# A fused state-space and feed-forward kernel on eight cores: matrices that couple the scan, other powers, and a new order of the first two groups

## The chip, the cores and the metric

The kernel runs on the 8 cores of one Trainium2 chip. Each core computes its own part of the output and none waits for another. The time is device microseconds of the slowest core. The kernel before takes 218.87 us (median of three runs, 218.75 to 220.51).

Engines are named as the profile names them: PE (TensorE), DVE (VectorE), ACT (ScalarE), POOL (GpSimd), SP (the queue that issues most transfers).

## The reference, cut to what matters

```python
# x: (32, 128, 2048); 64 complex modes for each of 128 channels
Ct = Cc * (jnp.exp(dtA) - 1.0) / A
P = dtA[:, :, None] * jnp.arange(length, dtype=jnp.float32)
K = 2.0 * jnp.einsum('hn,hnl->hl', Ct, jnp.exp(P)).real
y = jnp.fft.irfft(uf * kf[None], n=n)[..., :Lq]      # u convolved with K
y = (y + u * D[:, None]) * mask[:, None, :]
# rows of y (2048 long), quantized per row; the weights are integers
gate_out = _quant_gemm(qg, sg, w_gate, s_wgate)      # 2048 -> 1024
up_out = _quant_gemm(qu, su, w_up, s_wup)            # 2048 -> 1024
inter = jnp.clip(jax.nn.silu(gate_out) * up_out, -10.0, 10.0)
out = _quant_gemm(qi, si, w_down, s_wdown)           # 1024 -> 2048
x = x + out
```

## The kernel before

Each core has 16 channels in four groups of four (`CPG`); a group makes one tile of 128 rows (4 channels by 32 batch entries) for the feed-forward part. The sequence of 2048 is cut into blocks of 128 and super-blocks of 256.

**Convolution of group g.** `low_part` and `high_part` split the input into two float16 halves (`u`). `within(g, c)` multiplies a Toeplitz table `tab_t` (loaded from `kpad` in memory, where the kernel K was stored) with the input. The rest goes through a state of 64 complex modes: `states(g)` multiplies table B (`tab_b`) with the input, `double(g, n)` rotates state n and adds it to the next (six steps, the scan; each goes PE, `high_states` on ACT, `low_states` on DVE, PE), and `from_states(g, c)` multiplies table C (`tab_c`) with the states. Table C is made of powers of the modes (`z_all`, `es`, the products `d_of`), split by `high_c` and `low_c`. Table B is table C transposed (`turn_b`, copied by `turned_b`); for this the coupling coefficient of a mode is a complex number whose square root lies in C. `y_rows` copies the result, `turn_y` transposes it.

**Feed-forward of group m.** `scaled` (DVE) masks and smooths, `largest` and `scale` find the row scale (`rs_ready`), `rounded_gate` (ACT) and `rounded_up` (POOL) round, `turn_q` (PE) transposes, `turned_q` (ACT) copies into `qT`. `gate_up(m, n)`, n from 0 to 3, is one 512-column quarter of gate (0, 1) and up (2, 3), 16 products each. `gate`, `up`, `inner`, `largest_inner`, `scale_inner` (DVE), `silu` (ACT) and `weighted` (POOL) make the hidden row; `rounded_inner`, `turn_inner`, `turned_inner` turn it; `down(m, n)` multiplies with w_down; `result(m, n)` (DVE) scales and adds x.

`spread` puts the scale rows, 18 of them, on all partitions: one float32 product each, and a copy on ACT.

**What sets the order.** Every engine's program is written out by hand, and each works strictly in its order. Semaphores count what is done. The groups overlap: while group i is convolved, group i-1 passes gate and up, and group i-2 passes down. Weights are loaded by POOL's queue in pieces of 1 MB: w_gate (`wg`) and w_up (`wu`) by `load_w`, w_down (`wd`) by `load_wd`. The room of w_down holds, until the second convolution is over, tables and inputs of group 1 and products of the first three groups. Inputs come through slots (`x_stage`, parts of `qT`). The order before around the change is, on PE, both first convolutions, `states(2)`, then `turn_q(0, 0)`, `turn_y(1)`, `gate_up(0, 0)`; on ACT, `high_part(2, 0..2)` and `high_c(2)` stand ahead of `y_rows(1, 0)`.

## Time and profile before

| | |
|---|---|
| median of three runs | 218.87 us |
| the profiled execution's own time | 219.75 us |
| its span on the slowest core (core 0) | 218.2 us |
| spans of the eight cores | 207.6 to 218.2 us |
| PE, DVE busy | 178.0, 142.7 us |
| ACT, POOL busy | 90.9, 103.7 us |
| moved by DMA | 28.10 MB, mean 129 GB/s |

Rows of the timeline give the start in us from the span's start, the time, the engine, the line of the code, what is written and read, and how many instructions a row merges; square brackets give how long the engine stood idle before it and what ended that.

### The profile page before, as it was taken

The numbers are of one execution on the slowest core, as the hardware profiler recorded it, in microseconds if no ns is written. First come the engines' busy times: TensorE is split into PE (matmuls) and PEld (weight loads), VectorE is DVE, ScalarE is ACT, GpSimd is POOL, SyncE is SP. The second block draws the span as 40 slices with busy tenths as digits, with TensorE's granted clock in tenths as the row PEclk, the third lists the DMA queues.
The fourth block names the chain that finished last, engine by engine and source line by source line (L and its number), as shares of the span: only waits on it lengthen the run. The fifth ranks groups of instructions, "written<-read, shape, count | busy, mean of one in ns | idle before, by whom it ended". The sixth has DMA issues, their size and how long they took to land.

```text
span 218.2 us, 3509 instructions; the slowest of 8 cores (207.6 to 218.2 us)
## 1 busy us (share of the span) xinstructions
PE 178.0 (82%) x1319; PEld 103.1 (47%) x1333; DVE 142.7 (65%) x308; ACT 90.9 (42%) x144; POOL 103.7 (48%) x127
## 2 busy tenths in 40 slices
PE   0089996776788716989988699999999999999990
PEld 0033423554547504855646447454764455444450
DVE  6999999993211691064989199924639966348652
ACT  2645434446444135845742836461460343340100
POOL 8899669971940027940387086260000052040771
PEclk9999999799999995899999999999999999999997
DMA  4999999995689997199997025980001398000265
GB/s 88 211 208 196 167 157 164 211 156 100 96 138 188 208 229 160 46 153 161 165 161 134 3 91 198 199 187 5 0 3 39 101 136 285 20 0 0 81 175 131
DMA packets 16742, 28.10 MB, mean 129 GB/s; under 512 B 1740, under 2 KB 6092, under 8 KB 16470
## 3 DMA queue, kind: packets, MB, share of 16 engines
q0 software_dynamic: 5312, 12.58, 37.2%
q1 hardware_dynamic: 11414, 15.29, 28.3%
q8 instruction: 11, 0.18, 0.4%
q14 instruction: 5, 0.04, 0.1%
HBM read 36.24 MB, written 4.22 MB: 185 GB/s over the span
## 4 chain that ended last, share of the span: by engine, by line
PE 48%; DVE 25%; DMA 15%; ACT 5%; issue 4%; SPq 2%; ACTq 0%; DVEq 0%
PE mm_ps L1564 12%; DMA qT<-x_conv 11%; PE y_ps L1564 10%; PE y_ps L1604 5%; PE mm_ps L1604 5%; DMA kpad<-q_gate 4%; PE s_ps L1604 3%; DVE wd L1152 3%; PE y_ps L1492 2%; PE tp_ps L1546 2%; PE y_ps L1505 2%; DVE xs L938 2%; DVE q_gate L1263 2%; PE s_ps L1469 2%; DVE lam L1179 1%
## 5 line engine op out<-in xcount | busy, mean ns | idle before, releaser
L1214 DVE TENSOR_TENSOR xs<-tp_ps,inv_gu 128x1024 f32<-128x1024 bf16 x16 | 18.7, 1218 | 23.4 <-PE tp_ps L1522 23.4
L1564 PE MATMUL y_ps<-wu,qT 128*128 128x512 bf16 x124 | 28.5, 379 | 0.2
L1564 PE MATMUL mm_ps<-wg,qT 128*128 128x512 bf16 x122 | 28.4, 379 | 0.3
L648 POOL TENSOR_SCALAR xs<-xs,rs 128x2048 f32<-128x2048 f32 x4 | 7.9, 1978 | 35.4 <-DVE rs L1230 35.4
L643 POOL TENSOR_TENSOR q_gate<-q_gate,sw_u 128x512 f32<-128x512 f32 x8 | 10.0, 1270 | 24.4 <-ACT q_gate L779 24.4
L513 POOL TENSOR_TENSOR u<-x_stage,u 128x512 f16<-128x512 f32 x8 | 9.5, 1196 | 24.3 <-ACT u L714 24.2
L1564 PEld LDWEIGHTS mm_ps<-wg,qT 128*128 128x128 bf16 x128 | 12.1, 98 | 13.2
L1221 DVE TENSOR_REDUCE amax<-xs 128x1 f32<-128x2048 f32 x8 | 18.2, 2278 | 0.1
L1564 PEld LDWEIGHTS y_ps<-wu,qT 128*128 128x128 bf16 x128 | 11.9, 98 | 12.8
L1619 PE MATMUL tp_ps<-wd,pick 10*128 10x512 f32 x8 | 7.4, 1072 | 11.5 <-DMA wd<-s_down 11.5
L1164 DVE SCALAR_TENSOR_TENSOR xst<-s_ps,sign,xst 128x128 f16<-128x128 f32 x21 | 7.2, 344 | 14.2 <-ACT xst L747 14.2
L755 ACT ACTIVATE y<-y_ps 128x512 bf16<-128x512 f32 x16 | 9.3, 596 | 15.4 <-PE y_ps L1505 15.3
L747 ACT ACTIVATE xst<-s_ps,sign 128x128 f16<-128x128 f32 x21 | 7.7, 366 | 15.7 <-PE s_ps L1469 11.0
L772 ACT ACTIVATE qT<-tp_ps 128x1024 bf16<-128x1024 int16 x12 | 11.6, 1017 | 4.5 <-PE tp_ps L1546 4.5
L761 ACT ACTIVATE xs<-xs,rs 128x2048 f32<-128x2048 f32 x4 | 8.0, 1994 | 9.8 <-DVE rs L1230 9.8
L1604 PE MATMUL mm_ps<-wd,tab_t 128*128 128x512 bf16 (+1 forms) x54 | 11.6, 363 | 0.1
L1469 PEld LDWEIGHTS s_ps<-xst,lam 128*128 128x128 f16 x216 | 7.4, 96 | 8.6 <-issue 7.1
L1492 PE MATMUL y_ps<-u,tab_t 128*128 128x512 f16 x36 | 9.7, 379 | 2.1 <-DVE xs L1250 1.1
L1250 DVE SCALAR_TENSOR_TENSOR xs<-y_ps,sc,q_gate 128x512 bf16<-128x512 f32 x8 | 6.0, 748 | 7.8 <-PE y_ps L1564 7.8
L1604 PE MATMUL y_ps<-wd,tab_t 128*128 128x512 bf16 x47 | 11.0, 379 | 0.1
L714 ACT ACTIVATE u<-x_stage 128x512 f16<-128x512 f32 x8 | 5.0, 640 | 13.5 <-DMA x_stage<-x_conv 13.4
L1469 PE MATMUL s_ps<-xst,lam 128*128 128x32 f16 x216 | 8.2, 176 | 2.5 <-DVE xst L1164 2.5
(262 smaller groups left out, 400.4 us busy)
## 6 DMA issues: line engine op xcount, KB each, us to landing
wg<-w_gate POOLq DMA_DIRECT2D x4, 1024.0 KB, 22.5
wu<-w_up POOLq DMA_DIRECT2D x4, 1024.0 KB, 30.3
wd<-w_down POOLq DMA_DIRECT2D x4, 1024.0 KB, 18.3
x_stage<-x_conv SPq DMA_DIRECT2D x10, 256.0 KB, 6.8
inv_gu<-x_tok SPq DMA_DIRECT2D x2, 1024.0 KB, 10.7
out<-inv_gu SPq DMA_DIRECT2D x7, 256.0 KB, 3.2
qT<-x_conv SPq DMA_DIRECT2D x6, 256.0 KB, 7.9
tab_t<-kpad SPq DMA_DIRECT2D x3, 512.0 KB, 6.9
```

The costliest lines, as they stand in the source:

```text
L513: pool.tensor_tensor(out=u_of[g][:, c, 1, :], in0=x_slots[slot_of(n)], in1=u_of[g][:, c, 0, :], op=ALU.subtract).then_inc(u_lo, 1)
L643: pool.tensor_tensor(out=gate, in0=gate, in1=sw_u[:, part], op=ALU.mult).then_inc(weighed, 1)
L648: pool.tensor_scalar(xs[:, 1, :], xs[:, 1, :], rs[:, 1:2], ROUND, ALU.mult, ALU.add).then_inc(t_ready[1], 1)
L755: act.activation(y[:, :, c, :], y_ps[:, c % 2, :].rearrange("p (i b) -> p i b", b=B), ACT.Copy, scale=1.0 / KSCALE).then_inc(y_ready, 1)
L761: act.activation(xs[:, 0, :], xs[:, 0, :], ACT.Copy, scale=rs[:, 0:1], bias=ROUND).then_inc(t_ready[0], 1)
L772: act.activation(qT[:, n // 2, 8 * (n % 2):8 * (n % 2) + 8, :].rearrange("p k t -> p (k t)"), qT_ps[i][n].bitcast(I16), ACT.Copy).then_inc ...
L1214: last = dve.tensor_tensor(out=xs[:, g, part], in0=tp_ps[:, half, :], in1=inv_gu[:, g, part], op=ALU.mult)
L1221: dve.tensor_reduce(amax[:, g:g + 1], xs[:, g, :], axis=AX.X, op=ALU.max, apply_absolute_value=True).then_inc(amax_ready, 1)
L1469: last = pe.matmul(s_of[g][:, c, B * n + B:B * n + 2 * B], lam_of[g][:, w, c, :, :].rearrange("p f n -> p (f n)"), xst_of[g][:, v, c, B * ...
L1492: pe.matmul(y_ps[:, s, :], tab_t_g[:, c, w, 0:P], u[:, c, v, :], start=(w == 0 and v == 0), stop=False, skip_group_check=True)
L1564: last = pe.matmul(gu_ps[n], qT[:, g, k, :], w[:, k, 512 * half:512 * half + 512], start=(k == 0), stop=(k == NB - 1))
L1604: last = pe.matmul(dn_ps[m][n][:, 0:width], qiT_of[m % 2][:, k, :], wd[:, k, first:first + width], start=(k == 0), stop=(k == KIN - 1))
```

## The change

- The powers are 16 by 16 (`NC_E`, `NC_F`) where they were 32 by 8. POOL makes all of `es` by four doublings; DVE makes `z_all`.
- The square root goes. Table C is the plain powers. `coupling(g)` makes diagonal blocks of the coupling numbers (`m_of`, in the room of the states), and `turn_b` is now a product of table C with them, three terms for each 128 columns in place of two transpositions. The result is float32, so ACT's `high_b` and DVE's new `low_b` split it.
- `kpad` holds the high and low half side by side, so that one store and longer pieces carry them. Table 1 (`tab_t1`) goes to `d_last`, and `qT` is free for inputs: nine slots in place of four (`SLOT`).
- `low_part` of groups 0 and 1 moves from POOL to DVE. The product of table 2 (`make_d(2)`) on POOL waits for the second group's rotation.
- PE: `within` of group 0 stands between the steps of the first scan. `gate_up(0, 0)` and `gate_up(0, 1)` stand amid the second scan, and write to `s_ps`. The last two convolutions of group 1 and `states(2)` stand behind them, ahead of the up quarters.
- `hidden(0)`: up of group 0 is written over the gate's room.

```diff
-LOG_C, NC_E = 5, 32
-LOG_F, NC_F = 3, SUPER // NC_E
+LOG_C, NC_E = 4, 16
+LOG_F, NC_F = 4, SUPER // NC_E
...
 
             room = xs[:, 0, :]
+            if m == 0:
+                return (hg_room, qi_room, qi_room)
             return (hg_room, room[:, 0:INNER // 2].bitcast(BF16), qi_room)
...
+        m_of = [x.rearrange("p v c k -> p (v c k)")[:, 0:2 * CPG * 2 * MODES].rearrange("p (v c f n) -> p v c f n", v=2, c=CPG, f=2)
+                for x in xst_of]
...
+        x_slots += [qT[:, g, QH * n:QH * n + QH, :].rearrange("p a b -> p (a b)").bitcast(F32) for g in (1, 0) for n in range(2)]
+        x_slots += [inv_gu[:, 1, QUARTER * n:QUARTER * n + QUARTER] for n in range(2)]
+        rows_room = early(2 * 512, F32)
+        x_slots += [rows_room]
+        SLOT = (0, 1, 2, 3, 4, 5, 6, 7, 0, 1, 8, 0, 1, 0, 1, 0)
 
         def slot_before(n):
...
-        gu_ps = MM + YY
+        gu_ps = [SS + YY] + [MM + YY] * (GROUPS - 1)
...
-            for v in range(2):
-                sp.dma_start(kp[:, v, PAD:KROW].rearrange("h (a c) -> a h c", c=NC_E),
-                             k_st[0:NC_F, v, :, :]).then_inc(k_out, 16)
-            sp.wait_ge(k_out, 32)
+            sp.dma_start(kp[:, PAD:KROW, :].rearrange("h (a c) v -> a h (c v)", c=NC_E),
+                         k_st.rearrange("p h c v -> p h (c v)")).then_inc(k_out, 16)
+            sp.wait_ge(k_out, 16)
             sp.wait_ge(zero_out, 16)
 
             load_t(0)
             load_t(1)
-            for c in range(CPG):
+            for c in range(CPG - 1):
                 load_x(2, c)
 
             sp.wait_ge(conv_done, CPG)
             load_t(2)
+            load_x(2, CPG - 1)
             residual(0, 0)
...
+            def coupling(g):
+
+                if room_before[g] is not None:
+                    pool.wait_ge(conv_done, CPG * (room_before[g] + 1))
+                for v in range(2):
+                    pool.tensor_tensor(
+                        out=m_of[g][:, v, :, :, :].rearrange("p c f n -> p (c f) n"),
+                        in0=i64[:, :].unsqueeze(1).to_broadcast([P, 2 * CPG, MODES]),
+                        in1=g16[:, v, CPG * g:CPG * g + CPG, :].rearrange("p c f -> p (c f)").unsqueeze(2)
+                        .to_broadcast([P, 2 * CPG, MODES]), op=ALU.mult).then_inc(m_ready, 1)
...
+            pool.wait_ge(tt_in[0], 16)
+            load_w(0, 12)
+            load_w(1, 0)
+            pool.wait_ge(c1_lo, 2)
+            load_w(1, 4)
+            pool.wait_ge(g16_ready, 1)
+            pool.wait_ge(lam16_ready, 1)
+            pool.wait_ge(lam_ready[1], 2)
+            make_d(2)
             load_w(1, 8)
             load_w(1, 12)
-            make_d(2)
             low_part(2, 0)
-            low_c(2)
             low_part(2, 1)
             low_part(2, 2)
+            low_c(2)
+            coupling(2)
+            rounded_up(0)
             low_part(2, 3)
             rotation(2)
-
             pool.wait_ge(conv_done, 2 * CPG)
-            pool.wait_ge(c_lo, 2)
-            pool.wait_ge(spread_done, ROWS)
+            pool.wait_ge(c_lo, 1)
+            pool.wait_ge(u_lo, 3 * CPG)
             load_wd(0)
             load_wd(2)
-            rounded_up(0)
             load_wd(4)
             load_wd(6)
             weighted(0, 0)
             weighted(0, 1)
             rounded_up(1)
             make_d(3)
+            coupling(3)
+            low_c(3)
             low_part(3, 0)
             low_part(3, 1)
-            low_c(3)
             low_part(3, 2)
             low_part(3, 3)
...
-                    act.wait_ge(bT_done, 2 * g + n + 1)
-                    act.activation(tab_b[:, 2 * n:2 * n + 2, :, :].rearrange("p a b c -> p (a b c)"),
-                                   turn_16[g][:, 1024 * n:1024 * n + 1024], ACT.Copy).then_inc(tb_ready, 1)
+            def high_b(g, n):
+                act.wait_ge(bT_done, 2 * g + n + 1)
+                act.activation(tab_b[:, 2 * n:2 * n + 2, 0, :], b_ps[g][:, 2 * n:2 * n + 2, :], ACT.Copy).then_inc(tb_hi, 1)
 
             def high_states(g, n):
                 a, b = n, n + 1
...
-            spread(2)
-            y_rows(0, 0)
+            high_c(2)
+            high_part(2, 2)
             high_states(1, 4)
-            y_rows(0, 1)
+            high_part(2, 3)
+            silu(0, 0)
             high_states(1, 5)
-            y_rows(0, 2)
+            turned_q(0, 1)
             high_states(1, 6)
-            y_rows(0, 3)
-            high_part(2, 0)
-            high_part(2, 1)
-            high_part(2, 2)
-            high_c(2)
+            silu(0, 1)
             y_rows(1, 0)
             y_rows(1, 1)
-            high_part(2, 3)
+            high_b(2, 0)
+            high_b(2, 1)
             y_rows(1, 2)
-            turned_b(2)
             y_rows(1, 3)
...
                 turned_inner(i - 2)
                 if more:
+                    high_c(i + 1)
                     high_part(i + 1, 0)
                     high_part(i + 1, 1)
-                    high_c(i + 1)
                     high_part(i + 1, 2)
-                    turned_b(i + 1)
+                    high_b(i + 1, 0)
+                    high_b(i + 1, 1)
                     high_part(i + 1, 3)
                     high_states(i + 1, 0)
...
+            def low_b(g, n):
+                hs = slice(2 * n, 2 * n + 2)
+                dve.wait_ge(tb_hi, 2 * g + n + 1)
+                dve.tensor_tensor(out=tab_b[:, hs, 1, :], in0=b_ps[g][:, hs, :], in1=tab_b[:, hs, 0, :],
+                                  op=ALU.subtract).then_inc(tb_ready, 1)
...
-            low_states(0, 1)
-            dve.wait_ge(id_ready, 1)
-            dve.wait_ge(lam16_ready, 1)
-            rotation(1)
-            low_states(0, 2)
-            low_states(0, 3)
-            low_states(0, 4)
+            scaled(0, 0)
             low_states(1, 0)
-            low_states(0, 5)
+            largest(0, 0)
+            scale(0, 0)
             low_states(1, 1)
-            low_states(0, 6)
+            scaled(0, 1)
             low_states(1, 2)
+            largest(0, 1)
+            scale(0, 1)
             low_states(1, 3)
             low_states(1, 4)
+            gate(0, 0)
             low_states(1, 5)
             low_states(1, 6)
-            scaled(0, 0)
-            largest(0, 0)
-            scale(0, 0)
-            scaled(0, 1)
-            largest(0, 1)
-            scale(0, 1)
+            gate(0, 1)
+            low_b(2, 0)
+            low_b(2, 1)
 
             dve.wait_ge(qT_done, 2)
             scaled(1, 0)
             low_states(2, 0)
             largest(1, 0)
+            low_states(2, 1)
             scale(1, 0)
-            low_states(2, 1)
+            up(0, 0)
             low_states(2, 2)
 
             dve.wait_ge(qT_done, 4)
             scaled(1, 1)
             low_states(2, 3)
-            gate(0, 0)
-            gate(0, 1)
+            inner(0, 0)
             low_states(2, 4)
             largest(1, 1)
             scale(1, 1)
             low_states(2, 5)
-            up(0, 0)
-            inner(0, 0)
-            low_states(2, 6)
             up(0, 1)
             largest_inner(0, 0)
+            low_states(2, 6)
             inner(0, 1)
             largest_inner(0, 1)
             for i in range(2, GROUPS):
@@ -1367,6 +1397,8 @@
                 scale(i, 0)
                 result(i - 2, 2)
                 if more:
+                    low_b(i + 1, 0)
+                    low_b(i + 1, 1)
                     low_states(i + 1, 0)
...
-            def turn_b(g):
-
-                if g > 0:
-                    pe.wait_ge(c_lo, g)
+            def turn_b(g, first=0, end=CPG):
+
+                if first == 0:
+                    pe.wait_ge(m_ready, 2 * g + 2)
+                if g == 0 and first == 0:
+
+                    pe.wait_ge(spread_out, 6)
                 if g == 1:
 
-                    pe.wait_ge(k_lo, 1)
+                    pe.wait_ge(c1_lo, 2)
+                    pe.wait_ge(tb_ready, 2)
+                if g > 1:
+                    pe.wait_ge(c_lo, g - 1)
                 if g == 2:
 
                     pe.wait_ge(x_lo[1], STATES)
                 if g == 3:
 
                     pe.wait_ge(x_lo[0], 2 * STATES)
-                for c in range(CPG):
+                for c in range(first, end):
                     if g == 0 and c % 2 == 0:
                         pe.wait_ge(c0_lo, c // 2 + 1)
-                    for w in range(2):
-                        for odd in range(2):
-                            at = SUPER * (2 * c + w) + P * odd
-                            last = pe.transpose(turn_16[g][:, at:at + P], tab_c_of[g][:, c, w, P * (1 - odd):P * (1 - odd) + P],
-                                                ident16[:, :])
+                    for odd in range(2):
+                        for w, v in PARTS:
+                            last = pe.matmul(b_ps[g][:, c, P * odd:P * odd + P],
+                                             tab_c_of[g][:, c, w, P * (1 - odd):P * (1 - odd) + P],
+                                             m_of[g][:, v, c, :, :].rearrange("p f n -> p (f n)"),
...
-                    if step is not None and k == NB // 2 - 1:
-
-                        double(m + 2, step)
+                    if k in steps:
+
+                        double(*steps[k])
...
             states(0)
+            double(0, 0)
+            spread(10, 11)
+            double(0, 1)
+            spread(11, 12)
+            double(0, 2)
             spread(12, 13)
-            double(0, 0)
+            double(0, 3)
+            within(0, 0)
+            double(0, 4)
+            within(0, 1)
+            double(0, 5)
+            spread(13, 14)
+            from_states(0, 0)
+            from_states(0, 1)
             turn_b(1)
-            double(0, 1)
-            spread(13, 14)
-            double(0, 2)
+            within(0, 2)
+            from_states(0, 2)
+            within(0, 3)
+            from_states(0, 3)
+            spread(14, 15)
+            turn_y(0)
             states(1)
-            double(0, 3)
-            spread(14, 15)
-            double(0, 4)
+            spread(15, 16)
             double(1, 0)
-            double(0, 5)
-            spread(15, 16)
+            spread(16, 18)
+            within(1, 0)
             double(1, 1)
-            within(0, 0)
+            within(1, 1)
+            turn_q(0, 0)
             double(1, 2)
-            spread(16, SPREADS)
-            within(0, 1)
-            from_states(0, 0)
-            double(1, 3)
-            from_states(0, 1)
-            double(1, 4)
-            convolve(0, 2)
-            double(1, 5)
-            convolve(0, 3)
-            turn_y(0)
-            convolve(1, 0)
-            convolve(1, 1)
+            gate_up(0, 0, {3: (1, 3), 11: (1, 4)})
+            turn_q(0, 1)
+            gate_up(0, 1, {7: (1, 5)})
+            from_states(1, 0)
+            from_states(1, 1)
+            turn_b(2)
             convolve(1, 2)
-            turn_b(2)
             convolve(1, 3)
             states(2)
-            turn_q(0, 0)
             turn_y(1)
-            gate_up(0, 0, 0)
-            turn_q(0, 1)
-            gate_up(0, 1, 1)
-            double(2, 2)
-            gate_up(0, 2, 3)
+            gate_up(0, 2, {7: (2, 0), 14: (2, 1)})
+            gate_up(0, 3, {5: (2, 2), 13: (2, 3)})
+            turn_q(1, 0)
             double(2, 4)
-            turn_q(1, 0)
-            gate_up(0, 3, 5)
+            double(2, 5)
```

On PE, at the first products with w_gate (`wg`), the order before was this (`mm_ps<-ident,xs` is `turn_q(0, 0)`, `tp_ps<-ident,y` is `turn_y(1)`, `y_ps<-ident,xs` is `turn_q(0, 1)`, `s_ps<-u,tab_b` is `states(2)`):

```order
L1457 MATMUL s_ps<-u,tab_b 128x224 x24
L1546 MATMUL mm_ps<-ident,xs 128x128 x16
L1522 MATMUL tp_ps<-ident,y 128x128 x16
L1564 MATMUL mm_ps<-wg,qT 128x512 x8
L1469 MATMUL s_ps<-xst,lam 128x32 x12
L1564 MATMUL mm_ps<-wg,qT 128x512 x8
L1546 MATMUL y_ps<-ident,xs 128x128 x16
```

In the changed kernel PE has at that place (`mm_ps<-wd` are steps of the second scan, `tp_ps<-ident,xs` is `turn_q`, `y_ps<-wd` is `from_states(1, *)`):

```order
L1583 MATMUL tp_ps<-ident,xs 128x128 x16
L1512 MATMUL mm_ps<-wd 128x32 x12
L1606 MATMUL s_ps<-wg,qT 128x512 x4
L1512 MATMUL mm_ps<-wd 128x32 x12
L1606 MATMUL s_ps<-wg,qT 128x512 x8
L1512 MATMUL mm_ps<-wd 128x32 x12
L1606 MATMUL s_ps<-wg,qT 128x512 x4
L1583 MATMUL tp_ps<-ident,xs 128x128 x16
L1606 MATMUL s_ps<-wg,qT 128x512 x8
L1512 MATMUL mm_ps<-wd 128x32 x12
L1606 MATMUL s_ps<-wg,qT 128x512 x8
L1548 MATMUL y_ps<-wd 128x7x32 x12
```

`turn_q(0, 1)` now stands between the two gate quarters, and the second scan's steps lie inside them.

On POOL, between the inputs of group 2 and the loads of w_down, the order before was this (`tab_c` is `low_c(2)`, `lam` is `rotation(2)`, `xs<-xs,rs` is `rounded_up(0)`):

```order
L513 TENSOR_TENSOR u<-x_stage,u 128x512 [waits u_hi]
L633 TENSOR_TENSOR tab_c<-wd,tab_c 128x4x256 [waits c_hi]
L625 TENSOR_TENSOR lam<-i,lam 128x512 [waits step_done0,lam16_ready]
L625 TENSOR_TENSOR lam<-i,lam 128x512
L485 DMA wd<-w_down 128x2x2048 [waits spread_done,c_lo,conv_done]
L485 DMA wd<-w_down 128x2x2048
L648 TENSOR_SCALAR xs<-xs,rs 128x2048 [waits rs_ready]
```

In the changed kernel it is this (`xst<-i,g` is `coupling(2)`, the row that reads `wd` into `u` is `low_part(2, 2)`):

```order
L535 TENSOR_TENSOR u<-wd,u 128x512 [waits u_hi]
L626 TENSOR_TENSOR tab_c<-wd,tab_c 128x4x256 [waits c_hi]
L587 TENSOR_TENSOR xst<-i,g 128x512 [waits conv_done]
L587 TENSOR_TENSOR xst<-i,g 128x512
L641 TENSOR_SCALAR xs<-xs,rs 128x2048 [waits rs_ready]
L535 TENSOR_TENSOR u<-x_stage,u 128x512 [waits u_hi]
L618 TENSOR_TENSOR lam<-i,lam 128x512 [waits step_done0,lam16_ready]
L618 TENSOR_TENSOR lam<-i,lam 128x512
L504 DMA wd<-w_down 128x2x2048 [waits u_lo,c_lo,conv_done]
```

The rounding stands ahead of the last input, the rotation and all four loads, and behind the coupling blocks.

On DVE, in the pass of group 2 with the down results of group 0, the changed kernel has (`tab_b<-s_ps` are the two `low_b(3, *)`, `xst` is `low_states(3, 0)`; before, `xst` followed `z_all` directly):

```order
L1258 TENSOR_REDUCE amax<-xs 128x1 [waits xs_ready]
L1264 TENSOR_SCALAR sc<-amax 128x1 [waits amax_ready]
L1267 RECIPROCAL rs<-sc 128x1 [waits sc_ready]
L1333 SCALAR_TENSOR_TENSOR y_ps<-y_ps,sc_i,sw_d 128x512 [waits dn_done]
L1343 TENSOR_TENSOR z_room<-y_ps,z_room 128x512 [waits xo_in2,o_scaled]
L1137 TENSOR_TENSOR tab_b<-s_ps,tab_b 128x2x256 [waits tb_hi] x2
L1129 SCALAR_TENSOR_TENSOR xst<-s_ps,sign,xst 128x4x32 [waits x_hi1]
```

Two operations were added there, between a result and the first state of group 3.

## Rows read from the trace of the kernel before

**Rows 1.** The page: PE's busy time and share of the span.

```profile
PE 178.0 (82%) x1319; PEld 103.1 (47%) x1333; DVE 142.7 (65%) x308; ACT 90.9 (42%) x144; POOL 103.7 (48%) x127
```

**Rows 2.** The chain in order of time: start, us, what.

```profile
57.88 23.42 DMA qT<-x_conv
```

**Rows 3.** Timeline of PE: start, us, engine, line, operation, idle before.

```profile
39.17 0.62 PE L1438 MATMUL mm_ps<-ident,tab_c 128*128 128x128 f16 x8 [2.75 <-DVE tab_c L1158]
...
40.91 4.14 PE L1457 MATMUL s_ps<-u,tab_b 128*128 128x224 f16 x24
...
72.06 1.07 PE L1522 MATMUL tp_ps<-ident,y 128*128 128x128 bf16 x16 [0.69 <-ACT y L755]
...
83.52 1.44 PE L1492 MATMUL y_ps<-wd,qT 128*128 128x512 f16 x3 [6.44 <-ACT y L755]
...
90.05 2.46 PE L1457 MATMUL s_ps<-u,tab_b 128*128 128x224 f16 x24
...
93.77 1.06 PE L1522 MATMUL tp_ps<-ident,y 128*128 128x128 bf16 x16
94.90 1.67 PE L1564 MATMUL mm_ps<-wg,qT 128*128 128x512 bf16 x7
...
99.27 1.06 PE L1546 MATMUL y_ps<-ident,xs 128*128 128x128 bf16 x16
...
124.75 1.07 PE L1522 MATMUL tp_ps<-ident,y 128*128 128x128 bf16 x16 [2.16 <-ACT y L755]
...
133.56 2.49 PE L1457 MATMUL s_ps<-u,tab_b 128*128 128x224 f16 x24
```

**Rows 4.** Busy time and granted clock (PEclk) of short stretches.

```profile
41.00:42.00 1.00, 1.00 (x7) 0.81 (x8) 1.00 (x2) 1.00 (x2) 1.00 (x2) 0.50 1.02 229
...
82.00:83.50 1.50, 0.00 (x0) 0.01 (x1) 0.69 (x3) 1.50 (x3) 0.53 (x1) 0.50 0.86 118
...
88.00:89.00 1.00, 1.00 (x7) 0.59 (x6) 0.00 (x0) 1.00 (x2) 1.00 (x2) 0.61 0.26 98
```

**Rows 5.** Timeline of POOL.

```profile
21.39 0.33 POOL L560 TENSOR_TENSOR xs<-xs 128x64 f32<-128x64 f32 x1
...
77.16 1.15 POOL L513 TENSOR_TENSOR u<-x_stage,u 128x512 f16<-128x512 f32 x1 [14.75 <-ACT u L714]
82.97 2.12 POOL L633 TENSOR_TENSOR tab_c<-wd,tab_c 128x1024 f16<-128x1024 f32 x1 [4.65 <-ACT tab_c L730]
...
88.38 2.04 POOL L625 TENSOR_TENSOR lam<-i,lam 128x512 f16<-128x512 f16 x2
...
92.03 1.99 POOL L648 TENSOR_SCALAR xs<-xs,rs 128x2048 f32<-128x2048 f32 x1
```

**Rows 6.** Two lines of DVE: duration of one in ns, least, median, most.

```profile
L1171 DVE TENSOR_TENSOR wd<-wd x1: 1419/1419/1419, 32.6 to 32.6; 128x512 f32<-128x512 f32 x1
...
L1263 DVE TENSOR_TENSOR q_gate<-xs,inv_i x8: 691/692/2793, 112.5 to 199.9; 128x512 f32<-128x512 bf16 x8
```

**Rows 7.** Timeline of DVE.

```profile
46.02 0.33 DVE L1164 SCALAR_TENSOR_TENSOR xst<-s_ps,sign,xst 128x128 f16<-128x128 f32 x1
...
59.42 0.35 DVE L1164 SCALAR_TENSOR_TENSOR xst<-s_ps,sign,xst 128x128 f16<-128x128 f32 x1
...
94.49 2.35 DVE L1214 TENSOR_TENSOR xs<-tp_ps,inv_gu 128x1024 f32<-128x1024 bf16 x2 [11.73 <-PE tp_ps L1522]
...
120.55 0.16 DVE L1282 RECIPROCAL rs_i<-sc_i 128x1 f32<-128x1 f32 x1
```

**Rows 8.** Timeline of ACT.

```profile
81.31 0.63 ACT L714 ACTIVATE u<-qT 128x512 f16<-128x512 f32 x1 [1.32 <-DMA qT<-x_conv]
81.85 1.04 ACT L730 ACTIVATE tab_c<-wd 128x1024 f16<-128x1024 f32 x1
```

**Rows 9.** Landing of the w_down loads; one stretch's DMA share and GB/s.

```profile
DMA to landing us min/median/max: 11.0/18.3/24.9
...
95.00:100.00 5.00, 4.33 (x41) 2.32 (x41) 4.86 (x7) 1.17 (x4) 0.42 (x1) 1.00 1.06 175
```

630 lines of the change are left out of this document (323 added, 307 removed).

## Prediction

> **What bounds the kernel now.** Three views, in this order. The page: TensorE (PE) is busy 82% of the span, and its slices fall in the middle of it [rows 1]. The chain of waits in order of time says why: from 57.9 us it is one transfer of 23.4 us, the inputs of the third channel group, then two operations of ScalarE [rows 2]. ScalarE takes its work in order, so `y_rows(1, 0)` stood behind that input, and TensorE stood idle 6.4 us; its granted clock fell from full to half in that wait [rows 3, 4]. From `gate_up(0, 0)` at 94.9 us on TensorE has hardly a hole, so the time is: when that part starts, plus TensorE's work, plus new holes. The change tries to bring the part forward; so I follow it in the changed order from milestone to milestone. Times of "after" are worked out here; times of "before" are rows.
>
> **Start to first scan.** The square roots and the coefficient steps behind them go; POOL grows four doublings of three products and one sum, where three doublings of four and two ended at 21.7 us, and it starts some 1 us sooner (its index masks moved behind). That leaves the end at about 21.5 us [rows 5]. VectorE (DVE) then has, ahead of `low_states(0, 0)`: 6 products and sums of the first table, 8 more two-operand operations of 512 elements (2 `low_c`, 4 `low_part`, 2 `low_b`), 3 of 256, 2 for the rotation, 2 masks, some small ones. What does one of 512 cost? Beside a working POOL these took 1.4 to 2.8 us, alone 0.69 us [rows 6]. POOL now waits for a table load, so I take 0.69: (6 + 8 + 2) x 0.69 + 3 x 0.35 + 2 x 0.74 + 0.75 = 14.3, so 35.8 us against 46.0 [rows 7]. At the other end of the range (1.4 each) it would be 11 us later, and nothing below would be gained.
>
> **First scan.** Six steps took 13.4 us before [rows 7]. They hold as many row spreads and more VectorE work now; I keep 13.4. Last step done at 49.5. Behind it TensorE has four `from_states` (2.35), `turn_b(1)`, now 24 products of 128 columns (1.35, where 16 transposes took 0.9), two `within` (2.0), a spread (1.0): `turn_y(0)` at 56.1, against 72.1 [rows 3]. All of this is 16 us ahead.
>
> **Second scan.** `states(1)` ends at 59.5. ScalarE then wants a spread that TensorE runs only behind it, an input copy and `high_states(1, 0)`; VectorE, in order, stands there till 62.0. `largest` 2.3, `scale` 0.3, a state 0.35, `scaled(0, 1)` 2.4: 67.7. `turn_q(0, 0)` 0.9, its copy 1.0: `gate_up(0, 0)` at 69.4 against 94.9, 25.5 us ahead. Its 16 products with two steps of the scan, and a wait for `low_states(1, 3)`, end at 74.3.
>
> **The new wait.** Next in TensorE's order is `turn_q(0, 1)`, which needs `rounded_up(0)` of POOL. POOL has `low_part(2, 2)`, `low_c(2)`, `coupling(2)` ahead of it, and the first of them needs `high_part(2, 2)`, which ScalarE does behind `turned_q(0, 0)`, `high_states(1, 3)` and `high_c(2)`. From the copies' end at 70.3: 0.35 + 1.05 + 0.6 on ScalarE, then 1.15 + 2.1 + 2.05 + 2.0 on POOL [rows 5, 8] = 79.5. TensorE stands 5.1 us; queued behind are `gate_up(0, 1)`, which does not need that transposition, the whole second convolution and `states(2)`. Before, this transposition was at 99.3 [rows 3], so 19.8 us are still in hand.
>
> But what then lies ahead of `turn_y(1)` was done before it in the old order: turn 0.9, `gate_up(0, 1)` 3.8, `from_states` 1.2, `turn_b(2)` 1.35, two convolutions 3.2, `states(2)` 2.5 = 12.9, so 92.4. The clock: the granted clock stood at half from 82.0 to about 88.6 with a wait from 77.1 to 83.5, that is from about 5 us into the wait to about 5 us after its end; a shorter one at 36.4 also was followed by half clock at 41 [rows 3, 4]. A wait of 5.1 us is nearest to the first. 5.1 us of work at half rate cost 2.5: `turn_y(1)` at 95.0 against 93.8, and the 20 us are gone. Without the fall it is 92.4.
>
> TensorE: Matmul & The Clock Gate of the Trainium skill, section HAM oscillation, says that an engine kept waiting between bursts falls back to its slow clock and pays again in each next burst. The trace agrees at 82.0 (0.50 granted). By that rule a second wait, below, would pay as well: 1.7 us more, 220.0 in place of 218.3.
>
> **VectorE's train.** From `scaled(1, 0)` to `scale_inner(0)` VectorE took 94.5 to 120.7 = 26.2 us [rows 7]. The work that now lies in it: 2 x 2.36 + 2 x 2.28 + 7 x 0.3 + `up` 1.5 + `inner` (0.3 + 0.69 with POOL idle, 0.3 + 2.8 beside `make_d(3)`) + the inner maxima 1.55 + scales 1.0 = 19.5, with handovers 19.9. `gate(0, *)` moved ahead, and the waits of the old order (2.9 and 1.0 us) are filled. TensorE's own idle time there (about 4 us, as `double(2, 4)` and `double(2, 5)` stand with nothing between) is inside this. Behind it ScalarE's rounding, copies and `y_rows` as before, 120.7 to 124.75 = 4.1 us [rows 3, 7]: `turn_y(2)` at 95.5 + 24.0 = 119.5 against 124.75: 5.3 us ahead.
>
> **The second new wait.** For group 3 the low half of the coupled table is no longer in one copy of ScalarE: `low_b(3, 0)`, `low_b(3, 1)` stand on VectorE behind `result(0, 2)`, and `states(3)` waits for both. VectorE's order from `turn_y(2)`: 0.7, `scaled` 4.6, two results 2.85, `largest` and `scale` 2.65, `result(0, 2)` 1.4, two `low_b` 1.4 = 13.6. Before, `states(3)` began 8.8 after `turn_y(2)` [rows 3]. TensorE (9.3 with the longer `turn_b(3)`) stands 4.3 us. So `states(3)` ends at 119.5 + 13.6 + 2.45 = 135.5; before 133.56 + 2.49 = 136.05 [rows 3]. Its input is no later: `low_part(3, 3)` I put at `turn_y(2)` + 12. The clock: 4.3 us lie below the 5.1 of the sum's fall; I count nothing, and 1.7 (`states` took 4.14 at half clock, 2.46 at full [rows 3]) is the upper bound. What follows is the old order with TensorE full.
>
> **Sum.** -0.55 us on the profiled execution's own 219.75 (span 218.2) gives 219.2. The median of the runs is 218.87, 0.88 below that execution, so 218.3. The loads kept off the chain: w_down may be overwritten from the end of the second convolution (about 92) and is wanted at `turn_y(2)` + 1.1 = 120.6, 28.6 us. Before, its first issue was at 90.5, and the four landed up to 24.9 us after theirs, so by about 118.5 [rows 9]: 28 us. The cover is thin, but the result of the first product is wanted by VectorE only 2.5 us later, so up to some 3 us are free.
>
> **Rivals.** (1) Faster: the POOL chain does not hold TensorE, because ScalarE's or POOL's pieces fall into earlier waits or the first stretch runs ahead less than the second. For it: each piece alone is short. Against: they are in one order, each waiting on the last. Then the 5.1 and the 2.5 us of clock are back: 210.7. (2) Faster by less: the wait stands but the clock doesn't fall: 215.8. For it: waits of 2.1 us at 122.6 left the clock at full [rows 3]. (3) Slower: w_down lands later. With the two pairs in one piece and w_up's last 2 MB, two tables and inputs issued from 55 us on, the queues may still be busy at 92. It decides from 31.6 us after the first issue on; at a rate of 130 GB/s in place of 175 [rows 9] the 4 MB take 8 us longer, 5 us beyond the free part: 223.3. Against: w_up's last issue is at about 60. (4) The early stretch yields less because VectorE meets POOL or DMA after all. Each us passes through to the end; from 3 on it is slower: about 222. (5) The change doesn't do what it says for the matrices: no, 24 products replace 16 transposes in the order, at 0.45 us per group, counted.
>
> **How the numbers follow.** Forecast (no change that counts) 0.41; rivals 1 and 2 together 0.37, of that the first 0.17; rivals 3 and 4 0.22. A measurement of this kernel tells about 1% from nothing, 2.2 us. So faster 0.37, same 0.41, slower 0.22. The forecast's own range is 216.5 to 221.0. The wide one reaches half way and more into the faster case and to the third rival: 211.8 to 222.8.
>
> **What would show it.** In the profile after: the first `low_states` near 36 us; no chain piece of 23 us on an input; `gate_up(0, 0)` near 69; a wait of about 5 us of TensorE ahead of `turn_q(0, 1)`, released by POOL, and a granted clock of 0.5 behind it; `turn_y(1)` near 95; VectorE 20 us from `scaled(1, 0)` to `scale_inner(0)`; a wait of about 4 us ahead of `states(3)`, released by VectorE's `low_b`. If `gate_up(0, 0)` is later than 73, the early terms are wrong; if the first wait is under 2 us, the forecast is too high.

## The result, and the profile after

The changed kernel takes 222.9 us (median of four runs, 222.33 to 223.53) beside 218.8 us for the kernel before: ratio 1.017, 95% interval 1.009 to 1.024. Repeated on another chip it took 222.76 us, ratio 1.022 (1.016 to 1.029). So it is slower, since the interval lies above 1; whether by as much as 2% these runs leave open. It lies 4.6 us above the prediction. The profiled execution took 222.61 us. (The ratios, and the medians in the tables below, are of executions in which neither half of the chip was disturbed; the four kernels b0 to b3 have no ratio, as the kernel before was disturbed in nearly all executions beside them, and are compared with each other.)

From the page of the changed kernel, PE's busy time, the chain that ended last, and two groups of PE:

```profile
PE 185.1 (84%) x1362; PEld 105.5 (48%) x1362; DVE 139.0 (63%) x293; ACT 90.9 (41%) x169; POOL 84.7 (38%) x106
...
DMA wd<-w_down 13%; PE mm_ps L1606 9%; PE y_ps L1606 9%; PE mm_ps L1646 6%; PE y_ps L1535 4%; PE s_ps L1606 3%; PE y_ps L1548 3%; PE y_ps L1646 3%; PE s_ps L1646 3%; PE tp_ps L1583 3%; PE tp_ps L1670 3%; PE mm_ps L1475 3%; PE y_ps L1538 2%; PE s_ps L1670 2%; PE s_ps L1512 2%
...
L1646 PE MATMUL mm_ps<-wd,tab_t 128*128 128x512 bf16 (+1 forms) x56 | 14.9, 426 | 3.0 <-DMA wd<-w_down 3.0
...
L1583 PE MATMUL tp_ps<-ident,xs 128*128 128x128 bf16 x128 | 9.3, 230 | 4.9 <-issue 4.9
```

PE is busy 7 us longer than in [rows 1], though it has only 43 products more: a part of it ran at half clock, as the timeline shows. The chain no longer has the input of 23.4 us of [rows 2]; in its place stands the load of w_down. The timeline of PE, slowest core:

```profile
70.56 1.02 PE L1606 MATMUL s_ps<-wg,qT 128*128 128x512 bf16 x4 [0.47 <-ACT qT L764]
...
80.41 1.87 PE L1583 MATMUL tp_ps<-ident,xs 128*128 128x128 bf16 x16 [4.94 <-issue]
82.08 3.12 PE L1606 MATMUL s_ps<-wg,qT 128*128 128x512 bf16 x8
...
94.95 1.06 PE L1565 MATMUL tp_ps<-ident,y 128*128 128x128 bf16 x16
...
119.00 1.07 PE L1565 MATMUL tp_ps<-ident,y 128*128 128x128 bf16 x16 [1.50 <-ACT y L741]
123.08 6.50 PE L1646 MATMUL mm_ps<-wd,tab_t 128*128 128x512 bf16 x16 [3.01 <-DMA wd<-w_down]
...
136.31 2.47 PE L1500 MATMUL s_ps<-u,tab_b 128*128 128x224 f16 x24 [1.94 <-DVE tab_b L1137]
```

Granted clock of the two stretches with slow products (the third number from the end: 1.00 is full, 0.50 half; behind it the busy share of the DMA engines and GB/s):

```profile
80.40:85.00 4.60, 4.59 (x24) 2.75 (x25) 0.00 (x0) 1.94 (x2) 3.03 (x3) 0.55 1.10 202
...
123.10:129.60 6.50, 6.50 (x17) 2.36 (x18) 2.69 (x4) 0.63 (x1) 3.36 (x3) 0.55 0.55 92
```

Up to 119.0 the milestones are the predicted ones within 1.2 us: `gate_up(0, 0)` 70.6 (69.4), `turn_q(0, 1)` 80.4 behind a wait of 4.9 (79.5, 5.1), `turn_y(1)` 94.95 (95.0), `turn_y(2)` 119.0 (119.5). Against [rows 3] this is 24 us ahead, then 1.2 behind, then 5.8 ahead. What fails is the piece from `turn_y(2)` to the end of `states(3)`: 19.8 us where 16.05 were predicted and [rows 3] show 11.3. Ahead of `down(0, 0)` PE waits 3.0 us for w_down, and the 16 products behind it take 6.50 us where the same 16 take 3.62 at full clock. VectorE passes this on: in the same stretch it stands 2.37 and 1.42 us for products of w_down, together 3.8 us, about as much as the piece is longer than predicted, and `low_b(3)` comes behind both:

```profile
126.71 0.76 DVE L1333 SCALAR_TENSOR_TENSOR mm_ps<-mm_ps,sc_i,sw_d 128x512 f32<-128x512 f32 x1 [2.37 <-PE mm_ps L1646]
...
129.62 0.76 DVE L1333 SCALAR_TENSOR_TENSOR mm_ps<-mm_ps,sc_i,sw_d 128x512 f32<-128x512 f32 x1 [1.42 <-PE mm_ps L1646]
...
134.98 1.28 DVE L1137 TENSOR_TENSOR tab_b<-s_ps,tab_b 128x512 f16<-128x512 f32 x2
```

The scale on DVE (`rs`); POOL, ahead of the first wait (`low_part(2, 2)`, `low_c(2)`, `coupling(2)`, `rounded_up(0)`), and the issue of w_down:

```profile
71.35 0.16 DVE L1267 RECIPROCAL rs<-sc 128x1 f32<-128x1 f32 x1
...
73.12 1.16 POOL L535 TENSOR_TENSOR u<-wd,u 128x512 f16<-128x512 f32 x1 [10.04 <-ACT u L702]
74.24 2.12 POOL L626 TENSOR_TENSOR tab_c<-wd,tab_c 128x1024 f16<-128x1024 f32 x1
76.32 2.04 POOL L587 TENSOR_TENSOR xst<-i,g 128x512 f16<-128x512 f16 x2
78.35 1.97 POOL L641 TENSOR_SCALAR xs<-xs,rs 128x2048 f32<-128x2048 f32 x1
...
93.12 2.93 POOL L504 DMA_DIRECT2D wd<-w_down  x4 [9.68 <-PE y_ps L1548]
```

The rounding needs only a scale that VectorE had ready at 71.5; it stands behind 5 us of work that nobody waits for yet. PE's wait, which the profile puts down to "issue", ends at 80.4, where the rounding is done (78.35 + 1.97). w_down is issued at 93.1 and in at 123.1: 30.0 us, where the prediction had 28.

One more reading, of all cores. Spans and mean clock, before:

```profile
core 0: 218.2 us, clock 0.969
core 1: 217.2 us, clock 0.964
core 2: 215.9 us, clock 0.974
core 3: 208.5 us, clock 0.986
core 4: 207.6 us, clock 0.977
core 5: 214.8 us, clock 0.982
core 6: 209.8 us, clock 0.981
core 7: 212.9 us, clock 0.973
```

After, they are 216.6 to 220.8 with clocks of 0.938 to 0.953. Before, PE's idle time of [rows 3] ahead of `within(1, 2)` is 6.4, 5.7, 4.6 and 2.6 us on cores 0, 1, 2 and 7; core 5 has 1.0 there, and lost 5.2 us to tables from `kpad` that landed late; cores 3, 4 and 6 have none of it. So the late inputs of [rows 2] fall on some cores and not on others, and in this execution the slowest core is one that they fell on. The change takes that off every core and puts its own waits on every core: each of the three cores without late transfers is 9 to 12 us worse, the slowest core of each execution 2.6.

### The profile page after: what moved, and what is told of

Read it like the earlier page. It is cut to its first block, busy times and chain, and to the rows that moved or that the text cites. A ratio compares the mean times of both kernels' runs of the same rounds, so it can differ in the third digit from the quotient of the medians.

```text
span 220.8 us, 3576 instructions; the slowest of 8 cores (216.6 to 220.8 us)
## 1 busy us (share of the span) xinstructions
PE 185.1 (84%) x1362; PEld 105.5 (48%) x1362; DVE 139.0 (63%) x293; ACT 90.9 (41%) x169; POOL 84.7 (38%) x106
## 4 chain that ended last, share of the span: by engine, by line
PE 59%; DVE 17%; DMA 13%; issue 4%; ACT 3%; POOL 1%; DVEq 0%; POOLq 0%; ACTq 0%
DMA wd<-w_down 13%; PE mm_ps L1606 9%; PE y_ps L1606 9%; PE mm_ps L1646 6%; PE y_ps L1535 4%; PE s_ps L1606 3%; PE y_ps L1548 3%; PE y_ps L1646 3%; PE s_ps L1646 3%; PE tp_ps L1583 3%; PE tp_ps L1670 3%; PE mm_ps L1475 3%; PE y_ps L1538 2%; PE s_ps L1670 2%; PE s_ps L1512 2%
## 5 line engine op out<-in xcount | busy, mean ns | idle before, releaser
L1606 PE MATMUL y_ps<-wu,qT 128*128 128x512 bf16 x128 | 29.4, 379 | 0.0
L1606 PE MATMUL mm_ps<-wg,qT 128*128 128x512 bf16 x96 | 21.5, 379 | 0.0
L764 ACT ACTIVATE qT<-tp_ps 128x1024 bf16<-128x1024 int16 x16 | 15.4, 1018 | 8.9 <-PE tp_ps L1583 8.9
L1646 PE MATMUL mm_ps<-wd,tab_t 128*128 128x512 bf16 (+1 forms) x56 | 14.9, 426 | 3.0 <-DMA wd<-w_down 3.0
L1606 PEld LDWEIGHTS mm_ps<-wg,qT 128*128 128x128 bf16 x96 | 9.2, 98 | 10.4
L1583 PE MATMUL tp_ps<-ident,xs 128*128 128x128 bf16 x128 | 9.3, 230 | 4.9 <-issue 4.9
L1583 PEld LDWEIGHTS tp_ps<-ident,xs 128*128 128x128 bf16 x128 | 8.3, 103 | 6.3 <-issue 5.4
L501 POOL DMA_DIRECT2D wg<-w_gate x4 | 3.4, 853 | 20.6 <-DMA tab_t<-kpad 20.0
L535 POOL TENSOR_TENSOR u<-x_stage,u 128x512 f16<-128x512 f32 x7 | 8.1, 1159 | 7.9 <-ACT u L702 7.9
L1646 PEld LDWEIGHTS mm_ps<-wd,tab_t 128*128 128x128 bf16 x56 | 6.0, 110 | 10.4 <-issue 3.8
## 6 DMA issues: line engine op xcount, KB each, us to landing
wg<-w_gate POOLq DMA_DIRECT2D x4, 1024.0 KB, 17.4
wd<-w_down POOLq DMA_DIRECT2D x4, 1024.0 KB, 20.2
```

The costliest lines, as they stand in the source:

```text
L535: pool.tensor_tensor(out=u_of[g][:, c, 1, :], in0=x_slots[SLOT[n]], in1=u_of[g][:, c, 0, :], op=ALU.subtract).then_inc(u_lo, 1)
L764: act.activation(qT[:, n // 2, 8 * (n % 2):8 * (n % 2) + 8, :].rearrange("p k t -> p (k t)"), qT_ps[n].bitcast(I16), ACT.Copy).then_inc(qT ...
L1583: last = pe.transpose(qT_ps[n][:, P * k:P * k + P], q_of[g][:, P * blk:P * blk + P], ident[:, :])
L1606: last = pe.matmul(gu_ps[m][n], qT[:, g, k, :], w[:, k, 512 * half:512 * half + 512], start=(k == 0), stop=(k == NB - 1))
L1646: last = pe.matmul(dn_ps[m][n][:, 0:width], qiT_of[m % 2][:, k, :], wd[:, k, first:first + width], start=(k == 0), stop=(k == KIN - 1))
```

## The experiments

Seventeen kernels were run. For each the tables give two numbers from the PE timeline, as the median over its eight cores: the start of `turn_y(2)`, and from there to the end of `states(3)` ("stage"). Before: 119.9 and 12.1 (8.8 + 2.5 on the slowest core). Changed kernel: 119.0 and 18.9; repeated, 118.6 and 18.5.

### One delay at a time, and both

> The changed kernel once more, unedited, beside the kernel before on the same chip, as the yardstick for the three kernels beside it. Its ratio was 1.017 with an interval of 1.009 to 1.024, so some 222.5 us are expected, with the TensorE waiting about 3 us for w_down ahead of down(0,0), sixteen down products at half clock behind it, and 4.9 us ahead of turn_q(0,1). All theories agree here. Theory 1: the late landing of w_down (123.1 us, against 120.0 for the TensorE) and the half clock behind it are the loss. Theory 2: the chain of GpSimd ahead of rounded_up(0), which holds turn_q(0,1) until 80.3, is the loss. Theory 3: the term that decides is low_b(3), which the VectorE runs behind result(0,2), so that states(3) starts late whatever w_down does.

`a1`: three of the eight blocks of w_down early.

```diff
             rounded_up(0)
+            pool.wait_ge(c_lo, 1)
+            pool.wait_ge(u_lo, 11)
+            load_wd_one(5)
+            load_wd(6)
             low_part(2, 3)
...
             load_wd(0)
             load_wd(2)
-            load_wd(4)
-            load_wd(6)
+            load_wd_one(4)
```

> Blocks 5, 6 and 7 of w_down (three of eight, whose room the second group no longer needs after low_c(2) and low_part(2,2)) are loaded some 12 us earlier, at about 80 us; blocks 0 to 4 stay behind the second convolution. The load of five blocks, at the 30.0 us for eight, takes about 19 us and lands near 112. Theory 1: the wait of 3.0 us ahead of down(0,0) and the half clock behind it (6.5 us for 16 products against 3.45) go, states(3) starts near 133.1 (low_b, as predicted) instead of 136.3, and the kernel takes about 219.7 us, 3 less than the changed kernel. Theory 2: no more than 1 us is gained, since turn_q(0,1) stays at 80.4. Theory 3: the wait goes, but states(3) stays near 136 behind the VectorE, under 1 us gained.

`a2`: the rounding first.

```diff
             low_part(2, 1)
+            rounded_up(0)
             low_part(2, 2)
             low_c(2)
             coupling(2)
-            rounded_up(0)
```

> GpSimd runs rounded_up(0) ahead of low_part(2,2), low_c(2) and coupling(2): its scale is there at 71.5, so turn_q(0,1) can start near 75.4 instead of 80.4, right behind gate_up(0,0), and at full clock (transposes 1.0 for 1.87, eight products 1.9 for 3.12). The second convolution then ends 7 us earlier, at about 87.7, and w_down is issued there and lands near 116. Theory 2: the kernel takes about 216 us, 7 less. Theory 1: the load moves with the convolution that releases it, and so does all that stands between, so the wait ahead of down(0,0) stays near 3 us; the gain is that of the TensorE ahead of the load, so also some 5 to 7 us, but the wait and the half clock behind it are still seen. If the middle train of the VectorE does not move with it, 2 to 3 us.

> Both edits: rounded_up(0) first, and three blocks of w_down early. Theories 1 and 2 together: the two gains add, 7 + 3, so about 213 us, and no wait for w_down. Theory 3: the second of them is not seen, about 216.

| | us | ratio (95%) | `turn_y(2)` | stage |
|---|---|---|---|---|
| a0, changed kernel | 222.76 | 1.022 (1.016 to 1.029) | 118.6 | 18.5 |
| a1, w_down early | 223.44 | 1.026 (1.018 to 1.034) | 118.1 | 19.1 |
| a2, rounding first | 216.18 | 0.992 (0.988 to 0.996) | 112.0 | 18.5 |
| a12, both | 217.23 | 1.001 (0.996 to 1.006) | 112.1 | 18.8 |

Theory 2 is shown: 6.6 us where 7 were priced, and `turn_y(2)` and the end move by the same 6.6; that one line of order turns a loss into a gain of 0.4 to 1.2%. Theory 1 in its simple form falls: with w_down in time on all cores, nothing is won (a1). PE of a1, slowest core, and DVE in the same stretch:

```profile
122.42 3.62 PE L1652 MATMUL mm_ps<-wd,tab_t 128*128 128x512 bf16 x16
...
137.35 4.55 PE L1506 MATMUL s_ps<-u,tab_b 128*128 128x224 f16 x24 [6.53 <-DVE tab_b L1143]
```

```profile
132.14 0.74 DVE L1339 SCALAR_TENSOR_TENSOR y_ps<-y_ps,sc_i,sw_d 128x512 f32<-128x512 f32 x1
135.41 0.69 DVE L1349 TENSOR_TENSOR z_room<-y_ps,z_room 128x512 f32<-128x512 f32 x1 [2.53 <-DMA z_room<-x_tok]
136.02 1.28 DVE L1143 TENSOR_TENSOR tab_b<-s_ps,tab_b 128x512 f16<-128x512 f32 x2
```

The 16 products run at full clock, but now PE waits 6.5 us ahead of `states(3)`, and those products take 4.55 us for 2.47. `low_b(3)` is late because `result(0, 2)`, ahead of it in VectorE's order, waits for its residual. SyncE issues that behind inputs (3, 2) and (3, 3), and these wait for GpSimd. In a12 w_up came late as well, by 1.8 to 3.9 us on four cores.

### The delay behind the delay, and its clock

`b0`, and `b1` together with the early w_down:

```diff
-            for c in range(CPG):
-                load_x(3, c)
+            load_x(3, 0)
+            load_x(3, 1)
             residual(0, 2)
             residual(0, 3)
+            load_x(3, 2)
+            load_x(3, 3)
```

> The changed kernel, with the residual pieces (0,2) and (0,3) issued on SyncE ahead of the inputs (3,2) and (3,3) instead of behind them. In the run with w_down early, result(0,2) waited 2.53 us for its residual, which SyncE held back behind the input (3,3), and that in turn waited for GpSimd's low_part(3,1). Theory 4: behind w_down stands a second delay of the same length, this residual, and either alone hides the other. Then here, with w_down still late, the sum stays at 222.5 us (within 1 us of the changed kernel). If the residual is what decides alone, it is 2 us less; if it plays no part, this run and the next show no gain.

> Both: three blocks of w_down early, and the residual pieces ahead of the inputs (3,2) and (3,3). Theory 4: low_b(3) runs 2.5 us earlier than with w_down alone, the idle time ahead of states(3) falls from 6.5 us to about 4, states(3) starts 2.5 us earlier, and the kernel takes 220 to 221 us, 2 to 3 less than the changed kernel, where each edit alone gives nothing. Where inputs (3,2) and (3,3) now come later for it, states(3) waits for them instead and the gain is under 1 us.

`b3` puts 22 unused products in front of `turn_q(0, 1)`:

> The changed kernel with 22 products of 512 columns, whose result nobody reads, put into the 4.9 us in which the TensorE waits for rounded_up(0), so that it comes to turn_q(0,1) busy. It asks what the half clock behind that wait costs by itself. If the clock follows that idle time, the 16 transposes take 1.06 instead of 1.87 us and the eight products 1.89 instead of 3.1, all behind them starts 2.0 us earlier, w_down with it, and the kernel takes about 220.5 us. If the clock is not the idle time's, nothing changes but the busy time.

`c3`, w_down issued later, `e2`, ten unused products ahead of `down(0, 0)`:

> The changed kernel, with the four loads of w_down issued behind weighted(0,0) and (0,1) on GpSimd instead of ahead of them, some 5.5 us later (98.6 for 93.1). Taking this wait away gave nothing by itself, so it asks the other side. If w_down is level with the other delays (theories 1 and 4), each us of it is paid in full: the wait ahead of down(0,0) grows from 3 to 8.5 us and the kernel takes 228 us. If there were room behind it (theory 3), under 2 us are paid.

> The changed kernel itself with the ten products, whose result nobody reads, ahead of down(0,0), and nothing else: it splits the loss at w_down into the wait and the half clock. The wait ends when w_down lands, so it stays (2.3 us of it filled, under 1 us idle); if the half clock is what is left to win, 16 products take 3.63 for 6.5 us, states(3) starts 2.9 us earlier, and the kernel takes 220 us instead of 222.8, though the residual that result(0,2) waits for comes no sooner and may hold the gain to 1.5 us.

| | us | ratio (95%) | `turn_y(2)` | stage |
|---|---|---|---|---|
| b0, residual first | 223.3 | | 117.7 | 18.3 |
| b1, residual first, w_down early | 220.8 | | 119.2 | 17.4 |
| b3, products in the first wait | 221.7 | | 117.4 | 18.9 |
| c3, w_down later | 224.3 | 1.022 (1.015 to 1.029) | 118.6 | 20.2 |
| e2, products in the wait for w_down | 220.6 | 1.004 (1.000 to 1.008) | 118.9 | 16.6 |

Theory 4 is borne out: the residual alone gives nothing (b0, 223.3, beside 222.8 of the changed kernel on another chip), w_down alone nothing (a1, 223.4), both together 2.5 us (b1 beside b0). In b1 `states(3)` starts 13.3 us after `turn_y(2)` on every core, the prediction's 13.6; but it starts behind a 4.0 us wait and then takes 4.0 us, at a granted clock of 0.60 (core 3):

```profile
133.28 3.99 PE L1508 MATMUL s_ps<-u,tab_b 128*128 128x224 f16 x24 [4.03 <-DVE tab_b L1145]
```

c3 was mis-sized by me: the two `weighted` took 2.5 us, not 5.5, so the load came 2.5 us later. The wait of PE on its two slowest cores was 5.2 and 5.6 us for 3.0, and the stage 1.7 us longer than in a0. In the time this is not clear: 224.3 for 222.8 us, but the ratios of c3 and a0 are both 1.022. So 228 us did not come; w_down later is paid in the stage, in part.

e2 answers what is paid at w_down. Core 6, the same one as above:

```profile
119.51 1.07 PE L1565 MATMUL tp_ps<-ident,y 128*128 128x128 bf16 x16 [1.51 <-ACT y L741]
120.48 2.33 PE L1748 MATMUL mm_ps<-wg,ident 128*128 128x512 bf16 x10
123.67 3.63 PE L1646 MATMUL mm_ps<-wd,tab_t 128*128 128x512 bf16 x16 [0.85 <-DMA wd<-w_down]
...
134.03 2.47 PE L1500 MATMUL s_ps<-u,tab_b 128*128 128x224 f16 x24 [1.94 <-DVE tab_b L1137]
```

w_down lands no sooner, PE merely works while it waits, the clock behind it is full (1.00 from 123.1 to 129.6), and the stage of this core is 2.8 us shorter: all of the half clock. As the median over the cores it is 1.9 to 2.3 us, since in the changed kernel not every core has the half clock there. VectorE's two waits for these products shrink from 3.8 to 1.0 us:

```profile
125.61 0.76 DVE L1333 SCALAR_TENSOR_TENSOR mm_ps<-mm_ps,sc_i,sw_d 128x512 f32<-128x512 f32 x1 [0.75 <-PE mm_ps L1646]
...
127.33 0.76 DVE L1333 SCALAR_TENSOR_TENSOR mm_ps<-mm_ps,sc_i,sw_d 128x512 f32<-128x512 f32 x1 [0.24 <-PE mm_ps L1646]
```

The time is 2.2 us below a0's, 220.6 where 220 was expected, and the ratio falls from 1.02 to 1.004. So the wait as such was nearly hidden, as the prediction said ("up to some 3 us are free"): some 1 us of it is paid. What was not hidden is the clock behind it.

The length of a wait alone does not say what follows. In the kernel before, PE waits 2.2 us ahead of `turn_y(2)` on all eight cores; on four the 16 products behind it run at full clock (core 4), on four they take 5.1 to 5.3 us (core 1). The prediction had read core 0, a full one:

```profile
113.91 1.07 PE L1522 MATMUL tp_ps<-ident,y 128*128 128x128 bf16 x16 [2.16 <-ACT y L755]
114.82 3.62 PE L1604 MATMUL mm_ps<-wd,tab_t 128*128 128x512 bf16 x16
...
122.62 1.31 PE L1522 MATMUL tp_ps<-ident,y 128*128 128x128 bf16 x16 [2.17 <-ACT y L755]
123.72 5.10 PE L1604 MATMUL mm_ps<-wd,tab_t 128*128 128x512 bf16 x16
```

b3 fills the first wait in the same way as e2 the later one: the transpositions take 1.05 us for 1.87, the eight products 1.89 for 3.12, at a granted clock of 1.00 (core 1):

```profile
75.31 4.91 PE L1721 MATMUL s_ps<-wg,ident 128*128 128x512 bf16 x22
80.42 1.05 PE L1583 MATMUL tp_ps<-ident,xs 128*128 128x128 bf16 x16 [0.20 <-issue]
81.31 1.89 PE L1606 MATMUL s_ps<-wg,qT 128*128 128x512 bf16 x8
```

From `turn_q(0, 1)` to `turn_y(2)` it is 37.0 us against 38.6. The time is 1.6 us below b0, which stands here for the changed kernel; 2.0 were expected: where `turn_y(2)` comes sooner, w_down's wait is longer (up to 3.9 us).

### The other side: why the kernel before is as slow as it is

`c1` is the kernel before with the last 2 MB of w_up issued behind `low_part(2, 0)`:

> The kernel before, with the last two loads of w_up (2 MB) issued on GpSimd behind low_part(2,0) instead of ahead of make_d(2), so that they don't share the engines with the inputs (2,0) to (2,2). In its profiled execution five cores of eight have an idle stretch ahead of within(1,2) at 78 to 83.5 us (up to 6.44 us, inputs that landed late), and these five have spans of 212.9 to 218.2 us, the three without it 207.6 to 209.8. Theory 5: the time before is that of late inputs on the unlucky cores, and the change, with more input slots, takes this away and pays for it elsewhere. Then this kernel takes some 5 us less than the kernel before, 213 to 215, with no core above 213. If w_up is not what delays them, no difference.

It took 217.84 us, ratio 0.993 (0.990 to 0.996), where theory 5 had 213 to 215. The idle time at 78 to 83.5 is gone on all eight cores, as theory 5 says. But the slow cores did not become fast ones; no core came under 212.1: spans of 212.1 to 215.8 us in place of 207.6 to 218.2. w_up was then late by up to 3.4 us, and w_down by 0.9 to 3.5 on every core, with slow products behind it on five (4.9 to 5.9 us for the 16).

`d2` is the changed kernel with the four input slots of before:

```diff
-        SLOT = (0, 1, 2, 3, 4, 5, 6, 7, 0, 1, 8, 0, 1, 0, 1, 0)
+        SLOT = (0, 1, 2, 3, 0, 1, 2, 3, 0, 1, 2, 0, 1, 0, 1, 0)
```

> The changed kernel with the four input slots of before instead of nine: inputs (1,0) to (1,3) and (2,0) to (2,2) wait until the slot's last reader is done, as before. It takes back that one part of the change. Theory 5: the slots let inputs (2,0) to (2,2) be issued at 37 to 39 us instead of 56 to 59, and so take away the late inputs that cost the unlucky cores of the kernel before up to 10 us. Then gate_up(0,0) or the TensorE's wait ahead of turn_q(0,1) is 2 to 8 us later on some cores here and the kernel takes 225 to 229 us. If it is the shorter first stage alone that has taken them away, 222.8 as the changed kernel.

It took 225.79 us, ratio 1.032 (1.026 to 1.038): the slots are worth some 3 us. The time lies in theory 5's range, but not by its mechanism. Inputs (2, 0) to (2, 2) were issued at 41 to 53 us and none was late. What came later is a step of the first scan, at 36.2 for 34.2 us, and the store to `kpad`, issued at 31.45 for 29.28, as SyncE stood behind inputs of group 1 until their slots were read. So the slots are not what took the late inputs away; they help by keeping SyncE's queue free. That the shorter first stage did it is likely and not shown: the order of the loads of w_up changed as well.

### Versions with several edits

`b2` (a2, w_down's blocks 5 to 7 behind the landing of w_up, residual first, `low_b(3)` and its inputs sooner), `b5` (the same without the early blocks), `c2` (b5 and `turn_b(3)` ahead of `down(0, 0)`, with `high_b(3)` and `low_b(3)` moved up behind it), `d1` (b5 and the early blocks amid the second convolution), `d3` (b5 and ten unused products ahead of `down(0, 0)`), `e1` (d1 with six of them). In b5, beside a2 and b0:

```diff
             coupling(3)
-            low_c(3)
             low_part(3, 0)
             low_part(3, 1)
+            low_c(3)
...
-                    high_c(i + 1)
                     high_part(i + 1, 0)
                     high_part(i + 1, 1)
+                    high_c(i + 1)
...
-                result(i - 2, 2)
                 if more:
                     low_b(i + 1, 0)
                     low_b(i + 1, 1)
+                result(i - 2, 2)
+                if more:
                     low_states(i + 1, 0)
```

> A version meant to take all the delays away: rounded_up(0) ahead of low_part(2,2) on GpSimd; blocks 5 to 7 of w_down issued once w_up has landed (in the run with both edits they pushed w_up back by 3.9 us); the residual pieces ahead of the inputs (3,2) and (3,3); low_part(3,0) and (3,1) ahead of low_c(3), their rounded halves ahead of high_c(3) on ScalarE, and low_b(3) ahead of result(0,2) on VectorE. From the 216.2 us of the run with rounded_up(0) first: the wait of 2.9 us for w_down goes, the half clock behind it (6.22 for 3.62) goes, and states(3) starts near 124.5 instead of 129.65. Expected 211.5 us, between 210 and 215: the TensorE may have a new half clock where it now waits for low_b(3).

> A version meant to be better than both: rounded_up(0) ahead of low_part(2,2); turn_b(3) on the TensorE ahead of down(0,0), so that 1.5 us of products stand in the wait for w_down, with low_b(3) ahead of result(0,0) on VectorE, and the residual pieces ahead of the inputs (3,2) and (3,3). From 216.2: the wait for w_down falls by 1.5 us, the idle 1.9 us ahead of states(3) go, perhaps part of the half clock: 212.5 us, between 211 and 215.

> The version beside it without the move of turn_b(3): rounded_up(0) ahead of low_part(2,2); residual pieces ahead of the inputs (3,2) and (3,3); low_part(3,0) and (3,1) ahead of low_c(3), their rounded halves ahead of high_c(3), and low_b(3) ahead of result(0,2). The wait for w_down stays (about 2.9 us and the half clock), the 1.94 us ahead of states(3) fall to 0.5: 214.7 us, 1.5 less than with rounded_up(0) alone.

> The best version so far (rounded_up(0) ahead of low_part(2,2), the residual pieces ahead of inputs (3,2) and (3,3), the third table's inputs and low_b(3) sooner: 214.5 us) with blocks 5 to 7 of w_down issued when the second convolution is half done, some 4 us ahead of the other five. With the blocks at 80 us w_up came 2 to 4 us late on four cores, with them behind w_up's landing w_down came 5 to 8 us late on four. Theory 6: the transfers are at the rate that they can have from 40 us until w_down is in, so that an order among them only moves the wait from one product to another. Then w_down's wait falls by 1 to 2 us, w_up's grows by as much, and the time stays within 1 us of 214.5. If there is room between them, 212.5.

> The best version so far (214.5 us) with ten products of 512 columns, whose result nobody reads, ahead of down(0,0), while it waits for w_down (2.9 us, with the 16 products behind it at 5.3 us instead of 3.62). What that half clock costs by itself: if the products keep the clock, 1.5 us less, 213.0 us; a wait that stays idle for its last us may still drop it, and then nothing is gained.

> Both edits on the best version: blocks 5 to 7 of w_down when the second convolution is half done, and six products ahead of down(0,0). Alone they gave 213.35 and 212.66 from 214.51. With w_down earlier, the half clock behind it is gone on most cores already (3.63 us for the 16 products), so the two don't add: 212.5 us, between 211.5 and 214, and w_up's wait of up to 5.5 us is left on the unlucky cores.

| | us | ratio (95%) | `turn_y(2)` | stage |
|---|---|---|---|---|
| b2 (set of b0) | 219.49 | | 112.5 | 17.7 |
| c2 | 215.61 | 0.983 (0.977 to 0.989) | 112.3 | 19.0 |
| b5 | 214.4 | 0.978 (0.972 to 0.983) | 112.4 | 17.1 |
| d1 | 213.1 | 0.976 (0.968 to 0.985) | 113.1 | 14.4 |
| d3 | 212.3 | 0.975 (0.965 to 0.986) | 111.9 | 15.3 |
| e1 | 213.0 | 0.968 (0.962 to 0.974) | 112.3 | 14.4 |

b2 missed by 8 us: on four cores w_up landed at 90.6 to 91.5, and GpSimd, waiting for it, held back all of w_down (PE's wait 5 to 8.4 us on these). c2 missed as well (215.6 us, 212.5 expected): `turn_b(3)` needs `low_c(3)`, which GpSimd does behind `make_d(3)`, `coupling(3)` and two input halves, and PE stood 4.9 us ahead of it instead, with slow products behind:

```profile
117.57 2.12 POOL L628 TENSOR_TENSOR tab_c<-tab_b,tab_c 128x1024 f16<-128x1024 f32 x1
...
119.79 2.72 PE L1478 MATMUL s_ps<-xst,tab_c 128*128 128x128 f16 x24 [4.90 <-issue]
122.31 4.91 PE L1649 MATMUL mm_ps<-wd,tab_t 128*128 128x512 bf16 x16
```

In d1 w_down's wait is gone (1.2 us at most) and the stage is at its best, and w_up is late by up to 5.5 us on four cores. Theory 6 ("only moves the wait") thus holds for the waits; whether any time is left over is open, as d1 has 1.3 us less than b5 but nearly the same ratio. In d3 no core has a half clock behind w_down, and the stage is 1.8 us shorter than in b5; here too the ratios, 0.978 and 0.975, lie within each other's intervals. That d1's and d3's edits don't add up in full was expected; between d1, d3 and e1 these runs can't choose.

## Why the prediction was wrong, point by point

- **Start to second scan:** the sum is right, `turn_y(0)` at 56.5 (56.1), but two terms missed and cancelled. `low_states(0, 0)` came at 33.7, 2.1 us sooner than the 35.8 of the forecast; the choice of 0.69 us for VectorE's operations held. From there to the start of the scan's last state it took 15.9 us, where 13.4 had been kept from the old kernel.

```profile
33.69 0.34 DVE L1129 SCALAR_TENSOR_TENSOR xst<-s_ps,sign,xst 128x128 f16<-128x128 f32 x1
...
49.58 0.35 DVE L1129 SCALAR_TENSOR_TENSOR xst<-s_ps,sign,xst 128x128 f16<-128x128 f32 x1 [1.85 <-ACT xst L730]
```

- **"The new wait":** right in place, length (4.9 for 5.1) and in the clock behind it, and a2 gives back 6.6 us where rival 1 said 7.6. That the wait was a matter of order, and avoidable, was seen; its weight was in the sum.
- **"VectorE's train":** right, `turn_y(2)` at 119.0 for 119.5.
- **"The second new wait":** the working (13.6 us) is what b1 shows on all cores, 13.3. But it took for granted that `result(0, 2)` has its residual, a transfer queued on SyncE behind inputs that wait for GpSimd. And "the clock: I count nothing" was wrong for that case: a wait of 4.0 us was followed by 4.0 us for 2.47. The prediction had the counter-example in its own rows, the shorter wait at 36.4, 2.75 us long, with half clock behind it.
- **The step that failed** is the cover of w_down in the sum. The landing was put at about 120 us, just ahead of the need at 120.6. It came at 123.1: the issue was 1 us later, the load took 30.0 us for 28, and PE was there 0.5 us sooner, so it waited 3.0 us. The 3 us of free room were there for the wait, and nearly covered it. They were not for the half clock behind it, which the step did not count: 16 products took 6.50 us for 3.62. By e2 that is 2.8 us of the stage, and most of the 3.3 us by which `states(3)` ended later than predicted (138.8 for 135.5). Rival 3 had the place and, at 223.3, nearly the time, but not the mechanism: it priced a load 8 us longer and no clock. The load was 2 us longer, at a mean of 141 GB/s.
- **The clock behind a wait.** The section HAM oscillation of TensorE: Matmul & The Clock Gate, in the Trainium skill, tells of a kernel in which TensorE waits for a transfer between bursts of products and every next burst starts on the slow clock again. The prediction priced this for the wait ahead of `states(3)`, at 1.7 us, and left it out of the sum; for w_down it did not. The waits of 4.9 us (first wait), 3.0 (w_down) and 4.0 (b1) agree. The 1.94 us ahead of `states(3)` were followed by full clock, and the 2.2 us of the kernel before by either.
- **The rest of the 4.6 us:** 1.2 us is that the profiled execution before lay 0.9 above its median and the one after 0.3 below; the prediction took the first shift over to the new kernel. With three and four executions this can be chance. That the kernel before has a part that differs from core to core, and the changed one hardly has it, would explain it, and is not shown.

## What to carry to other kernels

Price a wait of TensorE as the wait plus the clock behind it, also where the wait itself is covered; a cover in time is no cover for the clock. Before taking a delay away, look at what else arrives at the same point: here w_down and a residual were nearly level and each hid the other, and only both together gave anything. And compare all cores, not only the slowest: a delay that falls by chance on some cores and one that falls on every core look alike in the slowest core's profile.

## What the runs showed that was not expected

- Ten products whose result nobody reads, put in a wait of 3 us, took 2.2 us off the changed kernel (222.8 to 220.6, ratio 1.022 to 1.004). From b5 to d3 the medians fall by as much, 214.4 to 212.3, but the ratios can't tell the two apart.
- Which cores get their transfers late changes from run to run. Of the same kernel some cores took 207.6 us and others 218.2, and an edit that delayed the last 2 MB of w_up by one table product and one input half evened them out to 212 to 216, with the mean over the cores at 213.5 us for 213.1.
- A queue that waits for one transfer before it issues the next can cost more than the crowding it avoids: b2, up to 8.4 us of wait for w_down where a2 has 0.7 to 3.6.
- The same wait can be followed by either clock: 2.2 us in the kernel before, with 3.62 us for 16 products on one core and 5.10 on another. One core's profile is no proof that a short wait is free.
